# q's inverse length applied in the masked maximum, lengths of q and k taken apart, and a new instruction order

### What does this kernel compute?

```python
def l2norm(t):
    return t / jnp.clip(jnp.linalg.norm(t, axis=-1, keepdims=True), 1e-12)
...
def _layer(x, wqkv, qs, ksc, wo, lg, lb, w1, b1, w2, b2):
    h = shift_token(x)
    q, k, v = jnp.split(h @ wqkv, 3, axis=-1)        # then to 8 heads of 64
    q = l2norm(q) * qs
    k = l2norm(k) * ksc
    q, k = rotary_xpos(q, k)      # cos, sin and a scale by position; linear in q and k
    o = local_attention(q, k, v)  # softmax over a masked band of 128 keys, scale 8
    x = x + o @ wo
    h = layernorm(shift_token(x)) * lg + lb
    a, g = jnp.split(h @ w1 + b1, 2, axis=-1)
    return x + (a * gelu(g)) @ w2 + b2
```

### What was edited?

q is no longer scaled on GpSimd: its inverse length becomes the per-row scalar operand of the masked maximum (where -1.0 stood), and the mask and k's rotary table change sign for it. Lengths and powers are computed for q and k in separate, half-sized instructions. The floor of the lengths becomes a second reduction (a maximum over a pair whose other member holds the floor), and the layer norms' epsilons are added by one instruction per tile. The planner gets other durations, lags and steering constants, LATE falls from 14 to 12, and every engine's order is laid down anew.

```diff
-BANKS, LATE = 8, 14
+FLOOR = 1e-24
+BANKS, LATE = 8, 12
-LAG = {"pe": 230, "act": 230, "dve": 180, "pool": 130, "sp": 2300}
-SWITCH, TABLES, SHY, PULL = 97, 1283, 0, 0.00871
+LAG = {"pe": {"pe": 0, "act": 205, "dve": 255, "pool": 200, "sp": 200},
...
+SWITCH, TABLES, SHY, PULL = 97, 1283, 40, 0.01129
...
             def turn_qk(l, n):
                 pe.wait_ge(unit_ready, nth("pool", "b_unit", (l, n)))
+                pe.wait_ge(rotated_q, nth("pool", "b_rotated_q", (l, n)))
...
+                dve.wait_ge(rnorm_q, nth("pool", "b_inverse_q", (l, n)))
                 bank = banks_of("b_scores", l, n)[s]
                 for c in range(CB):
                     o = s * CB + c
                     vec.tensor_tensor_reduce(b_prob[:, a, s, c, :], bank[:, c * P:(c + 1) * P], band[:, min(n % NT, 2 - n % 2), :],
-                                             -1.0, 3.0e38, ALU.add, ALU.min, b_negmax[:, a, o:o + 1]).then_inc(b_max_ready, 1)
-
-            def lengths(l, n):
-                a = PLACE[l, n] % 2
+                                             rnorm[:, a, 0, 2 * c + s:2 * c + s + 1], 3.0e38, ALU.add, ALU.min, b_negmax[:, a, o:o + 1]).then_inc(b_max_ready, 1)
+
+            def length_of_q(l, n):
                 dve.wait_ge(sq_q, nth("act", "b_square_q", (l, n)))
+                dve.wait_ge(rnorm_q, nth("pool", "b_inverse_q", before(l, n)))
+                vec.tensor_reduce(ssq[:, 0, :, 0], sq[:, 0, :, :], AX.X, ALU.add).then_inc(summed_q, 1)
+                dve.wait_ge(summed_q, nth("dve", "b_length_q", (l, n)))
+                vec.tensor_reduce(length[:, 0, :], ssq[:, 0, :, :], AX.X, ALU.max).then_inc(length_q, 1)
...
-                link(vec.tensor_reduce(ssq[:, a, :], sq[:].rearrange("p s h e -> p (s h) e"), AX.X, ALU.add))
-                vec.tensor_scalar(ssq[:, a, :], ssq[:, a, :], 1e-24, None, ALU.max).then_inc(ssq_ready, 1)
...
-                vec.tensor_scalar(ve_b[:, a:a + GROUP], mv_b[:, a:a + GROUP, 1], EPS, None, ALU.add).then_inc(var_b_ready, 1)
+                for k in range(GROUP):
+                    last = vec.tensor_scalar(ve_b[:, a + k:a + k + 1], mv_b[:, a + k, 1:2], EPS, None, ALU.add)
+                last.then_inc(var_b_ready, 1)
...
+            def rotation_sum(l, n, s):
                 a = PLACE[l, n] % 2
+                return gp.tensor_tensor(r1[:, a, s, :, :], r1[:, a, s, :, :], r2[:, s, :, :], ALU.add)
...
-                gp.tensor_tensor(r1[:, a, :, :, :], r1[:, a, :, :, :], r2[:], ALU.add).then_inc(rotated, 1)
...
+            def inverse_length_of_k(l, n):
+                pool.wait_ge(length_k, nth("dve", "b_length_k", (l, n)))
+                gp.tensor_tensor(rnorm[:, PLACE[l, n] % 2, 1, :], length[:, 1, :], minus_half[:], ALU.pow).then_inc(rnorm_k, 1)
+
+            def unit_k(l, n):
                 a = PLACE[l, n] % 2
...
-                gp.tensor_tensor(rnorm[:, a, :], ssq[:, a, :], minus_half[:], ALU.pow).then_inc(rnorm_ready, 1)
...
-                for s in range(2):
-                    last = gp.tensor_tensor(r1[:, a, s, :, :], r1[:, a, s, :, :], rnorm[:, a, s * HB:(s + 1) * HB].unsqueeze(2).broadcast_to([P, HB, E]),
-                                            ALU.mult)
-                last.then_inc(unit_ready, 1)
+                gp.tensor_tensor(r1[:, a, 1, :, :], r1[:, a, 1, :, :], rnorm[:, a, 1, :].unsqueeze(2).broadcast_to([P, HB, E]),
+                                 ALU.mult).then_inc(unit_ready, 1)
...
-    band = np.where(seen, 0.0, MASKED)
+    band = np.where(seen, 0.0, -MASKED)
...
-    for s, f in enumerate((scale * np.float32(8.0), np.float32(1.0) / scale)):
+    for s, f in enumerate((scale * np.float32(8.0), np.float32(-1.0) / scale)):
```

More of the change, by code:

```diff
@@ L72 @@
 Step = namedtuple("Step", "engine name args ns after mode frees")
-LAG = {"pe": 230, "act": 230, "dve": 180, "pool": 130, "sp": 2300}
-SWITCH, TABLES, SHY, PULL = 97, 1283, 0, 0.00871
-HURRY = {("act", "a_k"): -100, ("act", "a_q"): 100, ("act", "b_exp"): -400, ("act", "b_gelu"): 1500, ("act", "b_h"): 400,
[L76 to L81, removed]
+LAG = {"pe": {"pe": 0, "act": 205, "dve": 255, "pool": 200, "sp": 200},
+       "act": {"pe": 80, "act": 60, "dve": 131, "pool": 170, "sp": 100},
+       "dve": {"pe": 110, "act": 112, "dve": 100, "pool": 170, "sp": 100},
+       "pool": {"pe": 60, "act": 80, "dve": 80, "pool": 130, "sp": 100},
+       "sp": dict.fromkeys(("pe", "act", "dve", "pool", "sp"), 2300)}
+SWITCH, TABLES, SHY, PULL = 97, 1283, 40, 0.01129
+HURRY = {("act", "a_k"): -100, ("act", "a_q"): 100, ("act", "b_exp"): -400, ("act", "b_gelu"): 1500, ("act", "b_h"): 400,
+         ("act", "b_turn_p"): 200, ("act", "b_turn_qk"): 100, ("act", "b_v"): -100, ("dve", "a_q"): 400, ("dve", "a_y"): -100,
+         ("dve", "b_h"): 200, ("dve", "b_length_q"): -100, ("dve", "b_norm"): 100, ("dve", "b_turn_qk"): 200,
+         ("dve", "b_w2"): 100, ("dve", "end_stats"): -200, ("dve", "tables"): 1900, ("pe", "b_ffn"): 100,
+         ("pe", "b_scores"): 100, ("pool", "a_deviation"): 100, ("pool", "a_norm"): 300, ("pool", "a_scale"): 100,
+         ("pool", "b_deviation"): 700, ("pool", "end"): 700, ("pool", "end_deviation"): -2200, ("pool", "x_res"): 1500}
 FULL, HALF, COLS, QUARTER = "128x128", "64x128", "128x64", "64x64"
@@ L105, in make_plan @@
     for b in range(B):
-        step("sp", "x_t", (b,), 60, [("pe", "a_q", (b - 2, NT - 1, 1)), ("pe", "a_k", (b - 2, NT - 1)), ("pe", "a_v", (b - 2, NT - 1))])
-        step("sp", "x", (b,), 60, [("dve", "a_y", (b - 1, NT - 1))])
+        step("sp", "x_t", (b,), 450, [("pe", "a_q", (b - 2, NT - 1, 1)), ("pe", "a_k", (b - 2, NT - 1)), ("pe", "a_v", (b - 2, NT - 1))])
+        step("sp", "x", (b,), 450, [("dve", "a_y", (b - 1, NT - 1))])
         step("pool", "x_res", (b,), 1270, [("sp", "x", (b,))])
@@ L126, in make_plan @@
                 prob_t_free = unit(k - PROB_TS) and ("pe", "a_value", unit(k - PROB_TS))
-                step("pe", "a_scores", u, 1.66 * np_ * K + 60,
+                step("pe", "a_scores", u, 1.66 * np_ * K + 85,
                      [("act", "a_q", (b, i, 0)), ("dve", "a_q", (b, i, 1)), ("act", "a_k", t), prob_free], HALF,
@@ L142, in make_plan @@
             step("pe", "a_out", t, 1785, [("act", "a_value", (b, i, end))], FULL, [[("dve", "a_y", t)]])
-            step("dve", "a_y", t, 930, [("pe", "a_out", t), ("pool", "x_res", (b,)), ("pool", "a_norm", two_back)])
-            step("pool", "a_deviation", t, 530, [("dve", "a_y", t)])
-            step("pool", "a_norm", t, 380, [("pool", "a_deviation", t), ("sp", "end", ((n - 2 * NT) // GROUP,))])
+            step("dve", "a_y", t, 941, [("pe", "a_out", t), ("pool", "x_res", (b,)), ("pool", "a_norm", two_back)])
+            step("pool", "a_deviation", t, 600, [("dve", "a_y", t)])
+            step("pool", "a_norm", t, 762, [("pool", "a_deviation", t), ("sp", "end", ((n - 2 * NT) // GROUP,))])
     for place, (l, n) in enumerate(SEQUENCE):
@@ L153, in make_plan @@
         step("act", "b_h", k, copy_ns("act", P), [("pe", "b_h", k)])
-        step("dve", "b_h", k, copy_ns("dve", P), [("pe", "b_h", k)])
+        step("dve", "b_h", k, 326, [("pe", "b_h", k)])
         ready = [("act", "b_h", k), ("dve", "b_h", k)]
@@ L158, in make_plan @@
         step("pe", "b_v", k, 858, ready + [("pe", "b_value", two_ahead)], FULL, [[("act", "b_v", k)]])
[L159 to L162, removed]
+        step("act", "b_square_q", k, copy_ns("act", 512), [("pe", "b_q", k), before and ("dve", "b_length_q", before)])
@@ L163, in make_plan @@
+        step("dve", "b_turn_k", k, 1196, [("pe", "b_k", k), ("dve", "tables", (l,)), before and ("pool", "b_rotated_k", before)])
+        step("act", "b_square_k", k, copy_ns("act", 512), [("pe", "b_k", k), ("dve", "b_turn_k", k), before and ("dve", "b_length_k", before)])
+        step("dve", "b_turn_q", k, 1196, [("pe", "b_q", k), ("act", "b_square_q", k), before and ("pool", "b_rotated_q", before)])
         step("act", "b_v", k, copy_ns("act", 512), [("pe", "b_v", k)])
-        step("sp", "b_v", k, 150, [("act", "b_v", k)])
@@ L165, in make_plan @@
[L165 to L169, removed]
+        step("sp", "b_v", k, 900, [("act", "b_v", k)])
@@ new lines, in make_plan @@
+        for s in "kq":
+            step("dve", "b_length_" + s, k, 735, [("act", "b_square_" + s, k), before and ("pool", "b_inverse_" + s, before)])
+            step("pool", "b_inverse_" + s, k, 1470, [("dve", "b_length_" + s, k), before_2 and ("act", "b_exp", (*before_2, 1))])
+            step("pool", "b_rotated_" + s, k, 1010, [("dve", "b_turn_" + s, k)])
+        step("pool", "b_unit", k, 1010, [("pool", "b_inverse_k", k), ("pool", "b_rotated_k", k)])
+        step("pe", "b_turn_qk", k, 492, [("pool", "b_unit", k), ("pool", "b_rotated_q", k), ("pe", "b_scores", ahead)], HALF,
+             [[("act", "b_turn_qk", k)], [("dve", "b_turn_qk", k)]])
@@ L170, in make_plan @@
         step("act", "b_turn_qk", k, copy_ns("act", 512), [("pe", "b_turn_qk", k)])
```

(77 more changed lines are left out.)

19 lines of the change are left out of this document (10 added, 9 removed).

### What does the profiler show before the change?

How to read it: one execution, slowest core, us unless ns; L and a number is a source line. 1 busy time by engine, 2 the same in 40 slices (tenths; PEclk the granted TensorE clock), 3 DMA queues, 4 the chain that set the end, 5 groups by cost and what they waited for, 6 DMA issues and landing times.

```text
span 1263.6 us, 40694 instructions
## 1 busy us (share of the span) xinstructions
PE 1206.6 (95%) x15584; PEld 931.2 (74%) x15584; DVE 1054.6 (83%) x3824; ACT 995.8 (79%) x3098; POOL 991.2 (78%) x893
## 2 busy tenths in 40 slices
PE   8999999999999999999899999999999999998866
PEld 7678777877777777778677877777777777776655
DVE  6787998988887997898878989789897988969764
ACT  5786988898778887888588798878787878867653
POOL 3676997789767897779868889678986897978783
PEclk9999999999999999999899999999999999999979
DMA  6000000010000010000100001010000000000000
GB/s 214 18 11 23 19 19 18 15 27 19 15 19 22 19 27 15 10 23 18 27 6 22 20 18 27 15 23 14 15 19 23 10 23 11 22 20 22 13 15 18
DMA packets 21617, 29.50 MB, mean 23 GB/s; under 512 B 2864, under 2 KB 11952, under 8 KB 21296
## 3 DMA queue, kind: packets, MB, share of 16 engines
q1 hardware_dynamic: 20992, 26.11, 8.2%
q10 hardware_dynamic: 432, 0.79, 0.2%
HBM read 10.11 MB, written 2.10 MB: 10 GB/s over the span
## 4 chain that ended last, share of the span: by engine, by line
PE 75%; DVE 15%; POOL 5%; issue 3%; ACT 2%; DMA 1%; POOLq 0%; DVEq 0%; ACTq 0%
PE psum L600 10%; PE psum L573 10%; PE psum L735 6%; PE psum L586 6%; PE psum L672 4%; PE psum L609 4%; PE psum L700 4%; PE psum L548 4%; PE psum L645 4%; PE psum L707 3%; PE psum L743 3%; PE psum L640 3%; PE psum L635 3%; PE psum L556 2%; PE psum L563 2%
## 5 line engine op out<-in xcount | busy, mean ns | idle before, releaser
L779 ACT ACTIVATE prob<-prob,negmax 128x512 f32<-128x512 f32 (+3 forms) x512 | 284.8, 559 | 19.3 <-DVE negmax L915 17.4
L915 DVE CUSTOM_DVE_ANT_0 prob<-psum,causal 128x512 f32<-128x512 f32 (+3 forms) x512 | 232.9, 482 | 29.0 <-PE psum L573 27.2
L1101 POOL TENSOR_SCALAR prob<-prob,rowinv 128x384 f32<-128x384 f32 (+1 forms) x256 | 161.6, 645 | 90.8 <-DVE rowinv L921 90.1
L834 ACT ACTIVATE b_prob<-b_prob,b_negmax 128x128 f32<-128x128 f32 x512 | 199.1, 395 | 2.5 <-DVE b_negmax L987 2.4
L1128 POOL TENSOR_TENSOR rnorm<-ssq,minus_half 128x16 f32<-128x16 f32 x64 | 187.1, 2924 | 6.0 <-DVE ssq L995 5.3
L573 PE MATMUL psum<-k_t,q_t 64*128 64x384 f32 (+3 forms) x1024 | 183.2, 460 | 4.2 <-ACT sq L811 1.3
L600 PE MATMUL psum<-prob_t,v 128*64 128x128 f32 x2560 | 176.7, 278 | 4.4 <-issue 1.8
L1123 POOL TENSOR_TENSOR r<-r 128x1024 f32<-128x1024 f32 x64 | 151.7, 2370 | 29.2 <-DVE r L954 29.1
L600 PEld LDWEIGHTS psum<-prob_t,v 128*64 128x64 f32 x2560 | 136.6, 137 | 35.7 <-issue 17.3
L1143 POOL TENSOR_TENSOR b_prob<-b_prob,b_rowinv 128x1024 f32<-128x1024 f32 x64 | 121.5, 1898 | 33.1 <-DVE b_rowinv L1000 32.7
L1104 POOL TENSOR_TENSOR prob<-prob,rowinv 128x512 f32<-128x512 f32 x96 | 98.1, 1044 | 57.8 <-DVE rowinv L921 57.6
(11 more groups left out here) (103 smaller groups left out, 2889.9 us busy)
## 6 DMA issues: line engine op xcount, KB each, us to landing
vb_mid<-vb SPq DMA_DIRECT2D x112, 128.0 KB, 2.3
x_t<-in_x_t SPq DMA_DIRECT2D x8, 256.0 KB, 3.7
x_n<-in_x SPq DMA_DIRECT2D x8, 256.0 KB, 2.8
out<-x SPq DMA_DIRECT2D x16, 128.0 KB, 1.8
wqkv<-in_wqkv SPq DMA_DIRECT2D x1, 1536.0 KB, 10.7
w<-in_w SPq DMA_DIRECT2D x1, 682.0 KB, 12.4
wq<-in_wq ACTq DMA_DIRECT2D x2, 256.0 KB, 4.4
wout<-in_wout SPq DMA_DIRECT2D x1, 512.0 KB, 6.1
```

What stands on the lines that cost most here:

```text
L779: last = af(pr, pr, ACT.Exp, bias=negmax[:, k % 4, o:o + 1], scale=-1.0, accum_out=rowsum[:, k % 4, o:o + 1])
L834: last = af(pr, pr, ACT.Exp, bias=b_negmax[:, a, o:o + 1], scale=-1.0, accum_out=b_rowsum[:, a, o:o + 1])
L915: vec.tensor_tensor_reduce(prob[:, k % PROBS, h, p * K:(p + 1) * K], bank[:, p * K:(p + 1) * K], causal[:, S - K:S], -E ** -0.5, 3.0e38, A ...
L1101: last = gp.tensor_scalar(pr, pr, rowinv[:, k % 4, h:h + 1], 1.0, ALU.mult, ALU.mult)
```

### How long did it take before?

| part of the profile | kernel before |
|---|---|
| profiled execution, its own time / span | 1265.46 us / 1263.6 us |
| PE (TensorE matmul) busy | 1206.6 us, 95% of the span |
| DVE (VectorE) busy | 1054.6 us, 83% |
| ACT (ScalarE) busy | 995.8 us, 79% |
| POOL (GpSimd) busy | 991.2 us, 78% |
| mean granted TensorE clock | 0.989 |
| chain that ended last, by engine | PE 75%, DVE 15%, POOL 5%, issue 3%, ACT 2% |

### Faster or slower?

New time over old: 0.9713, so faster.

The changed kernel takes 1228.61 us (median of four runs, 1227.47 to 1228.84) against 1264.59 us before: a ratio of 0.9713 with a 95% interval of 0.9696 to 0.9730, 36 us less. The profiled execution took 1227.47 us with a span of 1225.7 us, 37.9 us under the span of before; the mean granted clock is 0.995 (0.989 before).

A forecast was written before the change was run, and what follows sets the result against it. The prediction took TensorE to bound the middle of the run, with a chain of waits through VectorE and GpSimd in the tail. 11 us there and 4 us in the middle gave 1265 - 15 = 1250 us, range 1237 to 1260 us.

The forecast's parts named there:

- the new order was put at zero: All engines' order: shying from TensorE's mode changes and lagging layer 2 earlier was put at zero on balance.
- TensorE's busy time was taken as fixed: TensorE, middle of the run: busy 196.84 of 200 us sampled, and the change takes no matmul away.
- That freed work on GpSimd and VectorE buys little where TensorE is the bound: Middle of the run: nearly all of some 100 us freed on other engines is off the path.
- 11 us of it in the tail: Last 114 us: four tiles whose chain lies bare, each about 2.8 us shorter, give 11 us.
- 4 us in the middle: Middle of the run: TensorE's small gaps, a few us in each 200, may give 4 us more.
- The 2.8 us per tile: Tail, way from squares to transposes: shorter by about 0.5 + 1.3 + 1.05 = 2.8 us for each tile.
- GpSimd's 67 us: GpSimd, per layer tile: one of two scalings of 1050 ns goes, 67 us over 64 tiles.
- k's power is 1.27 us shorter per tile: GpSimd, per layer tile: k's power runs on 8 columns, about half of the 2924 ns.
- The floor as a wait inside the instruction: VectorE's floor: most of its 716 ns is a wait the reduction avoids, some 0.5 us per tile, 32 us in all.

### Why was the prediction wrong?

The main cause is the new order of the instructions. Laid anew by the changed planner for the unchanged work, the order alone took the kernel from 1264.6 to 1237.0 us, 27.6 of the 36 us; the changed work alone, under the old order, took it to 1254.3 us.

- **The step that failed: the new order was put at zero.** The prediction was 1250 us, all of it from freed work. It saw that the new planner shies from changes of TensorE's tile shape (the rows x columns of the array that a step's matmuls use; SHY rises from 0 to 40 ns, while the 97 ns of SWITCH were counted before too) and put no number on that. TensorE's busy time was taken as fixed because no matmul is removed, but it fell from 1206.6 to 1185.3 us with the same 15584 matmuls, and TensorE changes its tile shape 396 times in place of 554. A change delays the next step's first matmul by 93 to 100 ns in the traces, and a later interval of that step by about 50 or 102 ns. The Trainium skill, TensorEngine Tiling (Array Packing), Key Properties, says that changing the tiling mode drains TensorE; the traces agree in that each change costs time, with the delays just given. With 79 matmuls of another shape added, the changed kernel took 1260.05 us, with 79 of the same shape 1236.18 us: some 157 ns for each of the 158 added changes. By that price the 158 changes saved are 25 us at most.
- **The busy time follows the order, not the work.** The clock has a part in the 21.3 us: TensorE was busy for 21.0 us at a granted clock of 0.50 (1.2 GHz, the lower of its two levels) in the kernel before and for 9.9 us in the changed one, which is worth about 5.5 us (an estimate: half of the difference). With that taken off in the same way, TensorE's busy time would be 1196 us before, 1195 us with the changed work under the old order, 1180 us in the changed kernel and 1179 us with the order alone. So the order brings about 16 us of busy time, where the price above gives 25; and the order alone has 457 shape changes to the changed kernel's 396, at the same busy time. The price of a change, times their number, does not give the whole account.
- **The order also halved the waits in the middle.** From 16 us on to the last 114 us TensorE's idle time fell from 22.0 to 11.6 us in the changed kernel and to 11.2 us with the order alone. How the 27.6 us divide exactly between shape changes and waits stays open: they trade against each other, since of 17.5 us of added matmuls of the same shape only 7.6 us reached the time. Which of the planner's new constants, lags and durations makes the better order is not shown either; LATE is not needed for it, as it stayed at 14 in the run with the order alone.
- **That freed work on GpSimd and VectorE buys little where TensorE is the bound: near in size (10 us against 15), wrong in place and in source.** The prediction put 11 us of it in the tail (the last 114 us) and 4 us in the middle. With the changed work alone TensorE's idle time fell by 7.3 us in the middle (22.0 to 14.7) and by 1.5 us in the tail (30.6 to 29.1); with the order alone it fell there by 2.1 us, and by 6.3 us with both. The 2.8 us per tile taken off the way to the transposes were counted for four tiles in a row. In the kernel before, the chain that ended last runs in these 114 us through GpSimd's power at two places and through its scalings of q and k at one (start us, us, group):

```profile
1170.79 2.89 POOL rnorm L1128
1173.75 2.06 POOL r L1135 x2
...
1198.49 2.34 POOL rnorm L1128
```

  Part of the 2.8 us was q's scaling, which brought nothing by itself, as told below. That the size came near is in part luck.
- **GpSimd's 67 us: the term was right, its companions were missed.** The scalings fell from 131.6 to 67.3 us, but two powers of 8 columns take 211.5 us where one of 16 took 187.1 us, and two rotation sums take 162.8 in place of 151.7 us. GpSimd is freed of 38 us, and k's power is 1.27 us shorter per tile, as predicted.
- **The floor as a wait inside the instruction: right.** The floor is the lower bound put on the summed squares. One of the 64 in the kernel before, beside GpSimd (start us, us, group):

```profile
622.33 1.90 POOL L1143 TENSOR_TENSOR b_prob<-b_prob,b_rowinv 128x1024 f32<-128x1024 f32 x1
622.35 1.92 DVE L995 TENSOR_SCALAR ssq<-ssq 128x16 f32<-128x16 f32 x1
```

  The 16 columns take 1.92 us and end with GpSimd's scaling at 624.2 us; over the 64 the time ran from 174 to 2065 ns. Of the 64, 42 took 219 ns and more, and each of these ended 27 to 35 ns after a GpSimd instruction that was running when it began; eight of the other 22 took 174 to 210 ns although a GpSimd instruction ran on beside them, so not every overlap blocks. As a reduction the floor takes 169 to 172 ns in all 64 tiles, for q and for k. The Trainium skill, SBUF — State Buffer, Who interferes with whom, says that `tensor_scalar` can enter a mode that uses a port pair shared with GpSimd, where the one that comes second waits for the other's whole instruction, and that `tensor_reduce` on this chip never contends; the trace agrees in these 42 and in all of the reductions. With the split and the new forms alone, q still scaled on GpSimd and the old order kept, VectorE's busy time fell from 1054.6 to 1023.5 us and the kernel took 1251.4 us, although GpSimd was busy for 1020.5 us in place of 991.2 us. How much of these 13 us the floor's form brings, and how much the split or the epsilons, is not shown.
- **What the row scale costs was left out.** The masked maximum with a row scale as its scalar takes 347 in place of 283 ns, 31 us over 512 instructions, which gave VectorE's saving back. Under the old order the kernel with q's scale in the maximum took 1254.3 us, without it 1251.4 us: the idea that names the change shows no gain there.
- **Whether the row scale pays in the change's own order stays open.** With q put back on GpSimd in that order the kernel took 1313.9 us, with 46.7 us of TensorE's waits at the transposes: that order takes q's power after k's scaling in 61 of the 64 layer tiles, and the old work needs it before. All the new work together is worth 8.4 us against an order laid for the old work (1237.0 to 1228.6 us); that order was found for the experiment, so another may move this.

### What carries over to other kernels?

Where the bound engine is busy for 95% of the span, ask what its busy time is made of before taking it as a floor: with matmuls of several tile shapes, count the shape changes in the order and price them from the trace (here about 0.15 us each), and check the product against the busy time (25 us against some 16 here). Judge a change that moves work and order together by two runs, the new work under the old order and the old work under a new one, before its idea is credited with the gain. Where a small elementwise operation on VectorE spreads widely in time (174 to 2065 ns here), look whether it ends with an instruction of another engine, as 42 of 64 did here. Its other form, together with the split and the epsilons' form, brought 13 us under the old order, and the larger rewrite beside it added nothing there.

### What did the runs show of the hardware?

- A shape change costs TensorE twice: the first matmul of the new shape starts 93 to 100 ns late, and another start inside that step comes later by about 50 ns (this kernel's steps of 64x128 and 128x64) or 102 ns (128x128).
- On GpSimd a power over 8 columns takes 1.65 us and over 16 columns 2.92 us, so two halves cost 13% more than the whole (211.5 against 187.1 us over 64 tiles).
- A scalar read per row in place of a constant made a 128x128 masked maximum on VectorE 64 ns longer (283 to 347 ns).
